# The neighbour sums of a batch move behind the second row tile of the next batch, on two alternating PSUM pairs

## The edit

The PE list of a batch was Wh 0, four sums, Wh 1, Wh 2, Wh 3; it is now Wh 0, Wh 1, four sums, Wh 2, Wh 3. The sums use pairs 3, 1, 3, 1 rather than 1, 2, 3, 1. The lists of ScalarE, VectorE and the DMA queue get another order.

```diff
--- before.py
+++ after.py
@@ -33,7 +33,7 @@
 
 
     WH_PAIR = (0, 2, 3, 1)
-    AGG_PAIR = (1, 2, 3, 1)
+    AGG_PAIR = (3, 1, 3, 1)
 
     LAST_PAIR = WH_PAIR
 
@@ -287,18 +287,17 @@
                 if after > 0:
                     load_next_stage(b + 1, 2, 4 * b + 3)
                     turn_x(b + 1, 0)
+                    load_next_stage(b + 1, 3, 4 * b + 4)
+                    turn_x(b + 1, 1)
                 turn_adj(b, 2, before)
                 if after > 0:
                     load_next_adj(b + 1, 0)
-                    load_next_stage(b + 1, 3, 4 * b + 4)
                 turn_adj(b, 3, before)
                 if after > 0:
                     load_next_adj(b + 1, 1)
                 if before > 0:
                     store_y(b - 1, 0)
                     store_y(b - 1, 1)
-                if after > 0:
-                    turn_x(b + 1, 1)
                 load_next_x(b, 0, before)
                 load_next_x(b, 1, before)
                 if after > 1:
@@ -454,7 +453,7 @@
 
                 pe.wait_ge(xT_lo_done, n + 1)
                 if before > 0:
-                    if t == 0:
+                    if t < 2:
                         pe.wait_ge(prod_done, n - T + 1)
                     else:
                         pe.wait_ge(v_done, n - T + 1)
@@ -490,10 +489,10 @@
             def agg_tile(b, t):
                 n = 4 * b + t
 
-                if t == 0:
-                    pe.wait_ge(prod_done, 4 * b + T)
-                elif t == T - 1:
-                    pe.wait_ge(v_done, n - T + 2)
+                if t < 2:
+                    pe.wait_ge(prod_done, n + 3)
+                else:
+                    pe.wait_ge(v_done, n - 1)
                 pe.wait_ge(adjT_done, n + 1)
                 for c in range(C):
                     bank = pairs[:, AGG_PAIR[t], cols(c)]
@@ -508,9 +507,9 @@
             def batch(b, s, before, after):
                 if before > 0:
                     wh_tile(b, 0, before)
+                    wh_tile(b, 1, before)
                     for t in range(T):
                         agg_tile(b - 1, t)
-                    wh_tile(b, 1, before)
                 else:
                     first_wh_tiles()
                 wh_tile(b, 2, before)
@@ -677,35 +676,36 @@
                     raise_powers(p, ALL)
                 part_planes(b, 3, before)
                 split_x(b, 2, False)
+                if after > 0:
+                    part_planes(b + 1, 0, 1)
+                split_x(b, 3, False)
                 if before > 0:
                     exp_v(p, 0, before - 1)
+                if after > 0:
+                    part_planes(b + 1, 1, 1)
+                if before > 0:
                     exp_v(p, 1, before - 1)
                     exp_v(p, 2, before - 1)
                 split_wh(b, 0, before, WH_PAIR[0])
                 if before > 0:
                     exp_v(p, 3, before - 1)
-                if after > 0:
-                    part_planes(b + 1, 0, 1)
+                split_wh(b, 1, before, WH_PAIR[1])
                 keep_adj(b, s, 0, before)
                 read_adj(b, s, 2, before)
                 keep_adj(b, s, 1, before)
                 read_adj(b, s, 3, before)
-                split_x(b, 3, False)
-                split_wh(b, 1, before, WH_PAIR[1])
                 if before > 0:
                     norm(p, 0)
                     norm(p, 1)
                 if after > 0:
-                    part_planes(b + 1, 1, 1)
-                keep_adj(b, s, 2, before)
-                if after > 0:
                     split_x(b + 1, 0, False)
                 split_wh(b, 2, before, WH_PAIR[2])
+                keep_adj(b, s, 2, before)
+                if before > 0:
+                    norm(p, 2)
+                    norm(p, 3)
                 if after > 0:
                     part_planes(b + 1, 2, 1)
-                if before > 0:
-                    norm(p, 2)
-                    norm(p, 3)
                 keep_adj(b, s, 3, before)
 
             split_x(0, 0, True)
@@ -972,52 +972,48 @@
                     coefs(p, p, 1 - s, ALL, before - 1)
                 join(b, 2)
                 split_x(b, 2, False)
+                join(b, 3)
+                split_x(b, 3, False)
+                if after > 0:
+                    join(b + 1, 0)
                 if before > 0:
                     scale(p, 0, before - 1, AGG_PAIR[0], p)
+                    elu(p, 0)
+                    residual(p, 0)
                     scale(p, 1, before - 1, AGG_PAIR[1], p)
-                    elu(p, 0)
-                if before > 0:
-                    residual(p, 0)
-                join(b, 3)
-                if before > 0:
+                    row_stats(p, 0, before - 1)
                     scale(p, 2, before - 1, AGG_PAIR[2], p)
                     elu(p, 1)
                     residual(p, 1)
                     scale(p, 3, before - 1, AGG_PAIR[3], p)
+                    row_stats(p, 1, before - 1)
                     elu(p, 2)
                     residual(p, 2)
-                    row_stats(p, 0, before - 1)
+                    wait_for_stats(p, 1, before - 1)
                 split_wh(b, 0, WH_PAIR[0])
+                if before > 0:
+                    row_mean(0)
+                    row_mean(1)
+                weigh(b, 0, before, WH_PAIR[0])
+                score(b, 0)
+                split_wh(b, 1, WH_PAIR[1])
+                weigh(b, 1, before, WH_PAIR[1])
+                score(b, 1)
                 if before > 0:
                     elu(p, 3)
                     residual(p, 3)
-                weigh(b, 0, before, WH_PAIR[0])
-                score(b, 0)
-                if before > 0:
-                    row_stats(p, 1, before - 1)
-                    wait_for_stats(p, 1, before - 1)
-                split_x(b, 3, False)
-                if before > 0:
-                    row_mean(0)
-                    row_mean(1)
-                split_wh(b, 1, WH_PAIR[1])
+                if after > 0:
+                    split_x(b + 1, 0, False)
+                    join(b + 1, 1)
                 if before > 0:
                     row_stats(p, 2, before - 1)
                     row_stats(p, 3, before - 1)
                     wait_for_stats(p, 3, before - 1)
-                weigh(b, 1, before, WH_PAIR[1])
+                split_wh(b, 2, WH_PAIR[2])
                 if before > 0:
                     row_mean(2)
                     row_mean(3)
-                if after > 0:
-                    join(b + 1, 0)
-                score(b, 1)
-                if after > 0:
-                    split_x(b + 1, 0, False)
-                split_wh(b, 2, WH_PAIR[2])
                 weigh(b, 2, before, WH_PAIR[2])
-                if after > 0:
-                    join(b + 1, 1)
                 score(b, 2)
 
             split_x(0, 0, True)
```

More of the change, by code:

```diff
@@ L698, in batch @@
                 if after > 0:
-                    part_planes(b + 1, 1, 1)
-                keep_adj(b, s, 2, before)
-                if after > 0:
                     split_x(b + 1, 0, False)
                 split_wh(b, 2, before, WH_PAIR[2])
-                if after > 0:
-                    part_planes(b + 1, 2, 1)
+                keep_adj(b, s, 2, before)
                 if before > 0:
@@ L708, in batch @@
                     norm(p, 3)
+                if after > 0:
+                    part_planes(b + 1, 2, 1)
                 keep_adj(b, s, 3, before)
```

## The program it belongs to

```python
# x: (32, 512, 1024) f32, adj: (32, 512, 512) 0/1, W: (1, 1024, 1024), a: (1, 16, 128, 1)
Wh  = (x @ W), seen as 16 heads of 64
e   = leaky_relu(Wh @ a[first half] + Wh @ a[second half])     # one score per row and head
att = softmax(where(adj == 0, -9e15, e), over neighbours) * adj
h   = att @ Wh                                                 # sums over neighbours
x   = layernorm(x + elu(h))
```

## The kernel as it stood

| | before |
|---|---|
| time, median of 3 | 1900.06 us (1899.29 to 1900.95) |
| the profiled execution | 1898.54 us, span 1896.7 us |
| PE busy | 1864.8 us, 98% |
| DVE (VectorE) busy | 1471.4 us, 78% |
| ACT (ScalarE) busy | 1072.9 us, 57% |
| POOL (GpSimd) busy | 220.0 us, 12% |
| granted TensorE clock, mean | 0.994 |
| DMA | 323.35 MB, mean 170 GB/s |

### One profiled run, no edit

The page is one execution under the profiler, slowest core; times in us unless marked ns, Lnnn a source line. Parts: engine busy times, 40 slices in busy tenths (PEclk is TensorE's granted clock), DMA queues, the critical chain, the costliest instruction groups (busy, mean ns, idle before and its releaser), DMA issues.

```text
span 1896.7 us, 25182 instructions
## 1 busy us (share of the span) xinstructions
PE 1864.8 (98%) x8210; PEld 1543.3 (81%) x8210; DVE 1471.4 (78%) x1887; ACT 1072.9 (57%) x1331; POOL 220.0 (12%) x590
## 2 busy tenths in 40 slices
PE   8999999999999999999999999999999999999995
PEld 6888888888888888888888888888888888888884
DVE  4877787777977778877779777888777797777886
ACT  5555565455555555654555555556555555555554
POOL 0011100111101111001111011110011110111103
PEclk9999999999999999999999999999999999999997
DMA  7675556765566765567655667555776656675543
GB/s 239 162 204 158 139 156 193 197 179 151 148 182 180 204 159 141 156 193 197 175 153 149 183 180 201 160 144 156 193 196 180 151 148 183 180 197 162 137 125 127
DMA packets 408058, 323.35 MB, mean 170 GB/s; under 512 B 340192, under 2 KB 340192, under 8 KB 407904
## 3 DMA queue, kind: packets, MB, share of 16 engines
q1 hardware_dynamic: 407888, 322.77, 63.0%
q10 hardware_dynamic: 144, 0.26, 0.0%
HBM read 173.02 MB, written 67.11 MB: 127 GB/s over the span
## 4 chain that ended last, share of the span: by engine, by line
PE 64%; DVE 11%; DMA 7%; issue 7%; ACT 5%; SPq 4%; POOL 2%; DVEq 0%; ACTq 0%; POOLq 0%
PE pairs L438 48%; PE pairs L504 16%; DMA turning<-turning 7%; ACT turning L588 2%; DVE p_sb L860 2%; SPq L277 2%; DVE stats L879 2%; DVE v_sb L855 1%; DVE prod L788 1%; ACT x_sb L666 1%; DVE wh_lo L781 1%; SPq L249 1%; DVE x_sb L866 1%; POOL rstd L377 1%; DVE e_row L793 1%
## 5 line engine op out<-in xcount | busy, mean ns | idle before, releaser
L438 PE MATMUL pairs<-w_hi,xT_hi 128*128 128x512 f32 x2048 | 798.2, 390 | 5.3 <-DVE xT_lo L766 3.2
L438 PE MATMUL pairs<-w_lo,xT_hi 128*128 128x512 f32 x2048 | 797.9, 390 | 0.0
L438 PE MATMUL pairs<-w_hi,xT_lo 128*128 128x512 f32 x2048 | 797.9, 390 | 0.0
L438 PEld LDWEIGHTS pairs<-w_hi,xT_hi 128*128 128x128 f32 x2048 | 385.3, 188 | 86.4 <-DVE xT_lo L766 4.1
L438 PEld LDWEIGHTS pairs<-w_hi,xT_lo 128*128 128x128 f32 x2048 | 385.2, 188 | 80.1
L438 PEld LDWEIGHTS pairs<-w_lo,xT_hi 128*128 128x128 f32 x2048 | 385.2, 188 | 79.8
L588 ACT ACTIVATE turning<-x_stage 128x2048 uint16<-128x2048 uint16 x126 | 239.3, 1899 | 272.5 <-DMA turning<-turning 269.3
L504 PE MATMUL pairs<-wh_hi,adjT 128*128 128x512 f32 x992 | 386.0, 389 | 0.3 <-DVE prod L788 0.3
L504 PE MATMUL pairs<-wh_lo,adjT 128*128 128x512 f32 x992 | 385.9, 389 | 0.0
L775 DVE COPY x_joined<-turning 128x2048 uint16<-128x2048 uint16 x126 | 168.3, 1336 | 191.5 <-DMA turning<-turning 190.9
L666 ACT ACTIVATE x_sb<-x_sb,shift,rstd 128x1024 f32<-128x1024 f32 x127 | 154.3, 1237 | 170.1 <-POOL shift L383 168.2
(11 more groups left out here) (72 smaller groups left out, 1141.2 us busy)
## 6 DMA issues: line engine op xcount, KB each, us to landing
x_stage<-in_x SPq DMA_DIRECT2D x128, 512.0 KB, 3.7
x_sb<-in_x SPq DMA_DIRECT2D x128, 512.0 KB, 4.0
out<-x_sb SPq DMA_DIRECT2D x127, 512.0 KB, 3.9
adj_int<-in_adj SPq DMA_DIRECT2D x128, 256.0 KB, 3.4
v_sb<-in_W SPq DMA_DIRECT2D x8, 256.0 KB, 7.2
x_sb<-in_W SPq DMA_DIRECT2D x8, 256.0 KB, 7.7
adjT_b<-adj_b SPq DMA_TRANSPOSE x128, 3.5
turning<-turning SPq DMA_TRANSPOSE x126, 5.3
```

The lines of the kernel that those rows point to most:

```text
L438: mm = pe.matmul(pairs[:, WH_PAIR[t], cols(c)], xs[:, t % 2, k, :], ws[:, k, cols(c)], start=(k == 0 and i == 0), stop=(k == K - 1 and i = ...
```

## On the chip

The kernel now needs 14.3% more time.

The kernel after takes 2170.71 us (median of 4, 2168.74 to 2172.5), the kernel before 1899.78 us (1899.29 to 1900.95). The ratio is 1.1428 with a 95% interval of 1.1411 to 1.1445: 271 us more, 8.7 us for each of the 31 batches that follow the first.

What follows compares the result with a forecast made beforehand. TensorE bounds the kernel at 58.03 us a batch; after the change a VectorE loop of 45.5 + 16.5 + 1.8 = 63.8 us does, 5.8 us more, 30 times: 174 us, thus 2074 us. Predicted 2075 us, range 2020 to 2125.

Steps and rivals of the forecast that it cites:

- VectorE's work: VectorE's busy time in a round of the changed kernel, put at 45.5 us a batch.
- five waits: VectorE's waits in a round, added to its work: 2.1 + 5.2 + 1.5 + 3.0 + 4.7 = 16.5 us.
- the exponent: VectorE's wait for the exponent of tile 0 ahead of the second scaling, 2 x 1.06 = 2.1 us a round.
- norms, plane split and Wh split at the end of the list: Last two norms, plane split, adjacency copy and Wh split past VectorE's last work, about 5.2 us a round.
- small waits: VectorE's small waits in a round, put at 1.5 us together.
- the turn of x tile 3: VectorE's wait for turned tile 3: 5.3 us less 2.3 us of other work, 3.0 us a round.
- the plane split and turn of the next tile 0: Wait for a 1.9 us plane split and 5.3 us turn, less 2.5 us of work: 4.7 us a round.
- handovers: Handovers and sharing of the DMA engines, some 1.8 us added to the 62.0 us round.
- The sentence on the other outcome: Not slower: VectorE's waits under 58.03 - 45.5 = 12.5 us a round keep TensorE full, 1900 us; within 0.2% chance 0.05.

## Afterwards

### Why the prediction was wrong

The direction and the mechanism were right, the size was not: 2075 us were predicted, with a range of 2020 to 2125, and 2170.7 us measured.

The prediction said that TensorE ran without idle time, 58.03 us a batch, so that the change could only lose. That held. That another round, through the lists of VectorE, ScalarE and the DMA queue, would take TensorE's place as the limit also held: with a third of the Wh products left out of the changed kernel, it still took 2161.7 us.

The prediction added up such a round from VectorE's work and five waits. Against the trace after, in the mean of 28 rounds: VectorE's work 45.5 us predicted and 45.8 measured; the exponent 2.1 and 2.3; norms, plane split and Wh split at the end of the list 5.2 and 5.0; small waits 1.5 and 1.5; the turn of x tile 3, 3.0 and 6.3; the plane split and turn of the next tile 0, 4.7 and 5.4. It added 1.8 us for handovers, taken from no row; 0.7 us are left for them. Its sum was 63.8 us, and the measured round is 67.1 us.

The step that failed is the term for the turn of tile 3, "5.3 us less 2.3 us of other work". It took the median time from issue to landing and let the turn be issued as soon as the join ahead of it was over. It was issued 3.5 us after that, as two adjacency turns (1.2 us of issue each) and two loads (0.45 us each) stood ahead of it in the in-order queue and could not start earlier themselves. These 3.3 us more of waiting are what the round was short by, the smaller misses cancelling, and over some 30 rounds they account for the 96 us that the predicted time was short by. With that turn put ahead of the adjacency turns the wait fell to 4.0 us in the mean and the kernel to 2107 us, 63 us less; the other part of the delay came back as a slower turn, 6.2 us from issue to join where it had been 5.1 us.

The trace before had this delay already. Its rows for VectorE and the DMA queue show the join of tile 2, the last of the transfers ahead, the turn of tile 3 issued 3.64 us behind that join, and the join of tile 3, which did not wait:

```profile
946.12 1.34 DVE L775 COPY x_joined<-turning 128x2048 uint16<-128x2048 uint16 x1
950.56 0.43 SPq L249 DMA_DIRECT2D adj_int<-in_adj  x1
951.10 2.99 SPq L268 DMA_TRANSPOSE turning<-turning  x1
955.87 1.34 DVE L775 COPY x_joined<-turning 128x2048 uint16<-128x2048 uint16 x1
```

There two scalings, the wait for an exponent and a residual stood ahead of the join of tile 3 and hid the delay. The change did not touch this part of the queue's order; it moved the join of tile 3 ahead of the scalings, and so laid the delay bare.

The sentence on the other outcome, that TensorE stays full if VectorE's waits stay under 12.5 us a round, left out that the kernel before already used all of them. With a quarter of TensorE's work removed, the kernel before took 1898.3 us beside 1904.1 us, 0.3% less. Its other engines needed about 58 us a batch by themselves, so nothing could hide a longer chain.

The main cause of the outcome: the new lists of VectorE, ScalarE and the DMA queue close a round of 67.1 us where TensorE needs 58.03 us, since three joins, two of them waiting for turns that can't overlap, stand ahead of the first scaling, and the kernel before had no room for it. Three moves in those lists (a join behind the first scaling, the turn of x tile 3 ahead of the adjacency turns, a plane split ahead of two norms) took the changed kernel from 2170.7 to 1952.0 us, 81% of the loss, with TensorE's list untouched. In the remaining 52.5 us (1.7 us a batch) the fourth sum waits 1.35 us in each batch for a pair of banks that the second scaling frees; how much of that is due to the two reused pairs and how much to the work that the list puts ahead of that scaling, a join of 1.19 us among it, was not tested. The new lists are not the only way to lose the time: with the old lists and TensorE's new order the kernel took 2163.3 us in one run, by another round, which does go through TensorE.

It stays open how much each of the three moves is worth in the presence of the others: the join and the turn took 90 and 63 us off when made alone, and the plane split was not run alone. A version with the sums behind the second row tile that reaches 1900 us was not found.

### What to carry to other kernels

A full TensorE says nothing of the room behind it: add up the round of every engine's list, waits included, and don't take idle time within a chain for room to spare. A cheap test is to leave out a part of the bottleneck's work; if the time stays, a second round of the same length stands behind it. A transfer's time runs from when its inputs are ready, so count what stands ahead of it in its in-order queue as well as the time from issue to landing. Such a delay can be read from the trace before, even where nothing waits for it yet.

### What the runs showed of the hardware

TensorE's clock fell once it stood. Windows of the kernel after, around the wait for the first scaling (columns as in the window rows, the clock third from the end):

```profile
1023.00:1027.00 4.00, 4.00 (x19) 3.34 (x18) 2.27 (x2) 2.86 (x2) 0.00 (x0) 1.00 0.18 49
1027.00:1031.00 4.00, 0.44 (x2) 0.02 (x1) 0.30 (x1) 0.00 (x0) 0.00 (x0) 0.92 0.99 213
1031.00:1034.00 3.00, 0.29 (x1) 0.29 (x2) 2.42 (x2) 0.23 (x1) 0.00 (x0) 0.50 0.00 0
1034.00:1038.00 4.00, 4.00 (x12) 3.14 (x12) 1.93 (x2) 3.68 (x3) 0.00 (x0) 0.60 0.00 0
1038.00:1042.00 4.00, 3.53 (x16) 2.60 (x15) 4.00 (x6) 2.12 (x2) 0.00 (x0) 1.00 0.82 198
```

The first matmul of the third sum, in TensorE's timeline:

```profile
1033.71 0.79 PE L503 MATMUL pairs<-wh_hi,adjT 128*128 128x512 f32 x1 [6.27 <-DVE v_sb L855]
```

After this idle stretch of 6.27 us the clock stood at 0.50, the 1.2 GHz level. The first matmul took 0.79 us and the next ones 0.63 us, where others take 0.39 us; from 1038 us the clock was back at 1.00. The section The HAM clock gate of the Trainium skill's page TensorE: Matmul & The Clock Gate says that half rate is the default and activity releases it; the trace agrees. Over the kernel the matmuls of the sums went from a mean of 389 ns to 435 ns (high part) and 425 ns (low part). This didn't set the time: TensorE had room in the 67 us round, and with a third of its Wh products left out the kernel took 2161.7 us instead of 2170.7 us.
